# LayerNorms of the memory stage and of the second KAN stage, for three of four groups, moved one block ahead

**Profiler page.** One profiled execution on the slowest core, in us unless ns is written; L12 is line 12 of the kernel. 1 busy time (PEld: TensorE's weight loads), 2 busy tenths in 40 slices (PEclk: granted clock), 3 DMA queues, 4 the chain that ended last, 5 costly groups with the idle time before them and its releaser, 6 DMA issues. The chain is left out here.

```text
span 1801.4 us, 34622 instructions; the slowest of 8 cores (1790.7 to 1801.4 us)
## 1 busy us (share of the span) xinstructions
PE 1501.9 (83%) x12526; PEld 1118.9 (62%) x12526; DVE 1248.0 (69%) x3067; ACT 1018.0 (57%) x2494; POOL 485.7 (27%) x648
## 2 busy tenths in 40 slices
PE   4699995689998798899987886799999967876867
PEld 2366773367887797677877884444444445675657
DVE  3775885589997564799875655388888726853854
ACT  3312543468887443688884442167777734752662
POOL 1272871254542000554520002100000015302310
PEclk9798997799999899899998997779999977987888
DMA  4000100111000100210001104322222111012000
GB/s 107 24 24 18 33 4 1 39 34 36 15 10 6 39 13 6 66 32 19 10 6 33 30 19 120 110 67 60 67 62 62 38 35 48 5 51 61 20 8 15
DMA packets 42857, 65.37 MB, mean 36 GB/s; under 512 B 8426, under 2 KB 26496, under 8 KB 41024
## 3 DMA queue, kind: packets, MB, share of 16 engines
q1 hardware_dynamic: 41472, 62.04, 12.1%
q0 software_dynamic: 288, 0.79, 0.1%
q10 hardware_dynamic: 928, 0.34, 0.1%
HBM read 51.78 MB, written 8.52 MB: 33 GB/s over the span
## 5 line engine op out<-in xcount | busy, mean ns | idle before, releaser
L2274 DVE TENSOR_REDUCE ah_mpart<-ah_ps_m 128x1 f32<-128x1024 f32 x192 | 228.2, 1217 | 54.0 <-PE ah_ps_m L2314 53.9
L2235 ACT ACTIVATE ah_pm<-ah_ps_s 128x512 f32<-128x512 f32 x384 | 204.6, 597 | 59.3 <-PE ah_ps_s L2332 54.7
L1360 POOL TENSOR_TENSOR wa_turned<-wa_by_cos,wa_by_sin 128x1024 f32<-128x1024 f32 x43 | 102.2, 2378 | 286.2 <-DVE wa_by_sin L1475 286.2
L2314 PE MATMUL ah_ps_m<-ah_k_st,ah_q_st 48*128 48x512 f32 x384 | 154.1, 481 | 26.4 <-DVE ah_mpart L2274 15.0
L1411 ACT ACTIVATE wa_pr<-wa_pr,wa_nmx 128x256 f32<-128x256 f32 x336 | 167.0, 509 | 7.4 <-DVE wa_nmx L1523 5.9
L2332 PEld LDWEIGHTS ah_ps_s<-ah_q_st,ah_k_st 50*128 50x128 f32 x512 | 82.2, 190 | 94.7 <-ACT ah_pm L2235 76.4
L2332 PE MATMUL ah_ps_s<-ah_q_st,ah_k_st 50*128 50x512 f32 (+1 forms) x512 | 136.8, 378 | 3.3 <-DMA ah_q_st<-ah_m2T 1.2
L1429 ACT ACTIVATE wa_pT<-wa_ps_p 128x512 f32<-128x512 f32 x168 | 92.5, 597 | 63.1 <-PE wa_ps_p L1631 63.1
L1352 POOL TENSOR_TENSOR wa_rn<-wa_ssm,consts 128x16 f32<-128x16 f32 x43 | 126.8, 2949 | 3.6
L1631 PE MATMUL wa_ps_p<-identity,wa_pr 128*128 128x128 f32 x672 | 105.8, 295 | 22.5 <-ACT wa_pr L1420 17.5
L1517 DVE CUSTOM_DVE_ANT_0 wa_pr<-wa_ps_s,wa_mask 128x256 f32<-128x256 f32 x336 | 121.8, 419 | 3.4 <-PE wa_ps_s L1682 3.0
(11 more groups left out here) (297 smaller groups left out, 4511.0 us busy)
## 6 DMA issues: line engine op xcount, KB each, us to landing
lw_stage<-in_l_w_dram SPq DMA_DIRECT2D x36, 256.0 KB, 3.7
ah_k_st<-k_parts SPq DMA_DIRECT2D x32, 256.0 KB
lw_stage<-in_l_wqkv_dram SPq DMA_DIRECT2D x24, 256.0 KB, 3.0
wa_table_in<-in_l_table_all_dram SPq DMA_DIRECT2D x32, 128.0 KB
k_parts<-ai_parts SPq DMA_DIRECT2D x16, 256.0 KB
ah_k_st<-k_parts SPq DMA_DIRECT2D x32, 128.0 KB
ah_q_st<-q_parts SPq DMA_DIRECT2D x32, 96.0 KB
late<-inner SPq DMA_DIRECT2D x42, 63.5 KB
```

Of the source, the lines that this page charges most:

```text
L1360: nc.gpsimd.tensor_tensor(turned[:, :, :], by_cos[:, :, :], by_sin[:, :, :], ALU.add).then_inc(sum_done, 1)
L2235: nc.scalar.activation(pm[:, i % RING * COLS:(i % RING + 1) * COLS], ps_s[i % 3][:, :], ACT.Exp, scale=DF ** -0.5).then_inc(p_ready, 1)
L2274: nc.vector.reduce_max(mpart[:, u, i // 2, i % 2:i % 2 + 1], ps_m[i % 2][:, :, :].rearrange("p a k -> p (a k)"), AX_X).then_inc(max_done, 1)
L2314: mm = nc.tensor.matmul(ps_m[i // 2 % 2][:, i % 2, :], q_st[MAX_ROWS, u, t * P:(t + 1) * P].bitcast(F32R), k_st[MAX_ROWS, u, ch * COLS:(ch ...
```

**Starting point.**

| what | before |
|---|---|
| median of 3 runs | 1810.1 us (1802.57 to 1916.78) |
| profiled execution, its own time | 1803.13 us |
| span of its slowest core (core 2) | 1801.4 us |
| PE busy in the span | 1501.9 us (83%) |
| DVE (VectorE) busy | 1248.0 us (69%) |
| ACT (ScalarE) busy | 1018.0 us (57%) |
| POOL (GpSimd) busy | 485.7 us (27%) |

**Task.**

```python
x = x + 0.5 * ffn(layernorm(x), Win, bin_, W1, b1, W2, b2, Wout, bout)       # first KAN stage
x = x + memory(layernorm(x), q_w, k_w, v_w, Wq, Wk, g_w, ..., ln_g, ln_b)    # memory stage
x = x + 0.5 * ffn(layernorm(x), Win, ...)                                    # second KAN stage
x = x + 0.5 * local(layernorm(x), wqkv, ...)                                 # two layers
x = x + attention(layernorm(x), Wq, Wk, Wv, Wo, bo)
x = x + 0.5 * local(layernorm(x), wqkv, ...)

def layernorm(x, eps=1e-05):
    return (x - mean(x)) / sqrt(var(x) + eps)

def ffn(x, Win, bin_, W1, b1, W2, b2, Wout, bout):
    s = x @ Win + bin_                        # 64 features
    h = relu(s[..., None] * W1 + b1)          # 16 units a feature
    return (sum(h * W2, -1) + b2) @ Wout + bout

def memory(x, ...):       # q, k, v, gate = projections of x; rope; ranks of q and k
    # M = M * decay + (gate * k / 4) v^T ; y = q M, over the tokens
    hres = x + y @ out_w.T + out_b
    return layernorm(hres) * ln_g + ln_b
```

**Change tried.** The blocks of the first KAN stage and of the scan take the statistics, the scale and `z` of groups 0 to 2 for the next stage, as soon as the group's residual is in `x`. The block behind normalises group 3 alone. `z` of all four groups lies in the buffer of the local stages' input, `inner`, which is allocated from the start; it is no longer double-buffered in the KAN stages, and the last stage's input is written into a group's part once that group's `z` has been turned. VectorE's order in the KAN stages is altered: weighing and residual have a lag of 4 and 5 in place of 3 and 4. In `decay_memory` VectorE and GpSimd get a new order. Cut to its core:

```diff
+class NextNorm:
+    GROUPS = NG - 1
+    def __init__(self, nc, sb, S, x, z, consts):
+        self.nc, self.x, self.z, self.consts = nc, x, z, consts
+        self.ln, self.s, self.z_next = LnBuffers(sb, "next"), LnSems(S, "next_ln"), S("z_next")
+    def stats(self, dve, n, p):
+        if n < self.GROUPS:
+            ln_stats(self.nc, dve, self.ln, self.s, self.x, n, p)
...
 # token_wise_kan
-        z = sb("kan_z", [P, 2, G, D])
+        following = NextNorm(nc, sb, S, x, z, consts) if inner is None else None
+        FIRST = 0 if arrived else NextNorm.GROUPS
...
                 def normalise(n, p):
-                    wait_reuse(dve, z_turned, n, 2)
-                    ln_apply(nc, dve, ln, stats, x, z, n, p, z_ready)
+                    if n >= FIRST:
+                        ln_apply(nc, dve, ln, stats, x, z, n, p, z_ready, FIRST)
...
+                def following_stats(n, p):
+                    dve.wait_ge(x_done, n * 2 + 2)
+                    following.stats(dve, n, p)
+                def following_z(n, p):
+                    dve.wait_ge(z_turned, n + 1)
+                    following.apply(dve, n, p)
-                pipeline(NG, 2, [(0, statistics), (0, prepare), (1, normalise), (2, out_bias), (3, weigh), (4, residual)] +
-                         ([(5, enter_stats)] if enter else []))(dve)
+                pipeline(NG, 2, [(0, statistics), (0, prepare), (1, normalise), (2, out_bias), (4, weigh)] +
+                         ([(5, residual), (6, enter_stats)] if enter else
+                          [(6, following_z), (5, residual), (5, following_stats)]))(dve)
...
 # decay_memory, GpSimd
-                    pipeline(NG, 2, [(0, lambda n, p: ln_scale(nc, pool, ln, stats, consts, n, p)), (0, zeros), (1, tables),
-                                     (2, add_biases)])(pool)
+                    scale(FIRST, FIRST % 2)
+                    pipeline(NG, 2, [(1, tables), (1, zeros), (0, add_biases)])(pool)
...
 # decay_memory, VectorE
-                    pipeline(NG, 2, [(4, ranks(0)), (3, turn_qk(0)), (4, ranks(1)), (3, turn_qk(1)),
-                                     (4, ranks(2)), (3, turn_qk(2)), (4, ranks(3)), (3, turn_qk(3)),
-                                     (2, cut_z), (1, normalise), (1, cut_proj), (1, decays), (0, lambda n, p: ln_stats(nc, dve, ln, stats, x, n, p))])(dve)
+                    statistics(FIRST, FIRST % 2)
+                    cut_proj(0, 0)
+                    cut_z(0, 0)
+                    normalise(FIRST, FIRST % 2)
+                    decays(0, 0)
+                    pipeline(NG, 2, [(2, ranks(0)), (1, turn_qk(0)), (2, ranks(1)), (1, turn_qk(1)),
+                                     (2, ranks(2)), (1, turn_qk(2)), (2, ranks(3)), (1, turn_qk(3)),
+                                     (0, lambda n, p: cut_z(n, p) if after_first(n) else None)])(dve)
...
 # memory_scan, VectorE
                 pipeline(TILES, 2, [(0, part_q), (0, set_factor), (4, once_in_two(add_out)), (1, take_own), (1, make_states),
-                                    (4, once_in_two(out_stats)), (5, once_in_two(centre)), (5, once_in_two(add_ln))])(dve)
+                                    (4, once_in_two(out_stats)), (5, once_in_two(centre)), (7, once_in_group(following_z)),
+                                    (5, once_in_two(add_ln)), (6, once_in_group(following_stats))])(dve)
...
 # build
+        inner = c.enter_context(nc.sbuf_tensor("inner", [P, (NT + 1) * D], F32))
+        z = inner[:, tile_at(0):tile_at(NT)].rearrange("p (n g d) -> p n g d", n=NG, g=G)
```

More of the change, by code:

```diff
@@ L127, in __init__, with ln_stats @@
             S(f"{name}_{x}") for x in ("parts", "mean_var", "var_eps", "rstd"))
-def ln_stats(nc, dve, b, s, x, n, p):
+def ln_stats(nc, dve, b, s, x, n, p, first=0):
     for j in range(b.g):
@@ L134, in ln_stats @@
         nc.vector.bn_stats(b.parts[:, p, j, :], x[:, at:at + D]).then_inc(s.parts, 1)
-    dve.wait_ge(s.parts, n * b.g + b.g)
+    dve.wait_ge(s.parts, (n - first) * b.g + b.g)
     for j in range(b.g):
@@ L146, in ln_scale, with ln_apply, scale, apply @@
     nc.gpsimd.tensor_tensor(b.rstd[:, p, 0:g], b.var_eps[:, p, 0:g], consts[:, 0, 0:g], ALU.pow).then_inc(s.rstd, 1)
-def ln_apply(nc, dve, b, s, x, z, n, p, z_ready, slot=None):
-    dve.wait_ge(s.rstd, n + 1)
+def ln_apply(nc, dve, b, s, x, z, n, p, z_ready, first=0):
+    dve.wait_ge(s.rstd, n - first + 1)
     for j in range(b.g):
         at = (n * b.g + j) * D
-        nc.vector.tensor_scalar(z[:, p if slot is None else slot, j, :], x[:, at:at + D], b.mean_var[:, p, j, 0:1],
+        nc.vector.tensor_scalar(z[:, n, j, :], x[:, at:at + D], b.mean_var[:, p, j, 0:1],
                                 b.rstd[:, p, j:j + 1], ALU.subtract, ALU.mult).then_inc(z_ready, 1)
+class NextNorm:
[6 more added lines that the diff above has]
+            ln_stats(self.nc, dve, self.ln, self.s, self.x, n, p)
+    def scale(self, pool, n, p):
+        if n < self.GROUPS:
+            ln_scale(self.nc, pool, self.ln, self.s, self.consts, n, p)
+    def apply(self, dve, n, p):
+        if n < self.GROUPS:
+            ln_apply(self.nc, dve, self.ln, self.s, self.x, self.z, n, p, self.z_next)
 class KanWeights:
@@ L165, in __init__ @@
         sb = lambda name, shape, dt=F32: c.enter_context(nc.sbuf_tensor("kan_" + name, shape, dt))
-        sb_early = lambda name, shape, dt=F32: c_early.enter_context(nc.sbuf_tensor("kan_" + name, shape, dt))
+        sb_early = lambda name, shape, dt=F32: c_early.enter_context(nc.sbuf_tensor("kan_" + name, shape, dt, side="right"))
         NF, HID = self.NF, self.HID
@@ L185, in load, with token_wise_kan @@
             eng.dma_start(to, src).then_inc(loaded, 16)
-def token_wise_kan(nc, x, ident, kan, consts, arrived=None, loaded=None, inner=None, prefetch=None):
+def token_wise_kan(nc, x, z, ident, kan, consts, arrived=None, loaded=None, inner=None, prefetch=None):
     NF, HID, ON_PE = kan.NF, kan.HID, kan.ON_PE
@@ L234, in _, with scale @@
                     nc.gpsimd.memset(kan.b2_rows[:, :], 1.0).then_inc(cleared, 1)
-                pipeline(NG, 2, [(0, lambda n, p: ln_scale(nc, pool, ln, stats, consts, n, p))] +
-                         ([(6, lambda n, p: enter.scale(pool, n, p))] if enter else []))(pool)
+                def scale(n, p):
+                    if n >= FIRST:
+                        ln_scale(nc, pool, ln, stats, consts, n - FIRST, p)
+                pipeline(NG, 2, [(0, scale)] + ([(6, lambda n, p: enter.scale(pool, n, p))] if enter else
+                                                [(6, lambda n, p: following.scale(pool, n, p))]))(pool)
             @block.vector
@@ L293, in statistics @@
                         dve.wait_ge(arrived[n], 16)
-                    ln_stats(nc, dve, ln, stats, x, n, p)
+                    if n >= FIRST:
+                        ln_stats(nc, dve, ln, stats, x, n, p, FIRST)
                 def enter_stats(n, p):
@@ L337, in cut_bias, with enter_inner @@
                     nc.scalar.activation(kan.bias_high[32:33, :], kan.bias_row[32:33, :], ACT.Identity).then_inc(bias_high, 1)
+                def enter_inner(n, p):
+                    act.wait_ge(z_turned, n + 1)
+                    enter.apply(act, n, p)
                 pipeline(NG, 2, [(2, turned), (3, relus(0, HID)), (2, cut_bias)] +
-                         ([(7, lambda n, p: enter.apply(act, n, p))] if enter else []))(act)
+                         ([(7, enter_inner)] if enter else []))(act)
             @block.tensor
@@ L349, in turn @@
                     wait_reuse(pe, zT_ready, n, 1, KD)
[L350 to L355, removed]
+                    if n >= FIRST:
+                        pe.wait_ge(z_ready, (n - FIRST) * G + G)
+                    turn_group(nc, ps_t, z, ident, n).then_inc(z_turned, 1)
                 def sum_bias(n, p):
@@ L436, with decay_memory @@
 DECAY_MIN = 1e-8
-def decay_memory(nc, x, ident, consts, w, loaded, W):
+def decay_memory(nc, x, z, ident, consts, w, loaded, W):
     DH = 16
@@ L452, in decay_memory @@
         decay = sb("decay", [P, 2 * B])
-        z = sb("z", [P, NG, G, D])
         powers = sb("powers", [P, 2, CL + 8])
@@ L474, in decay_memory @@
             ps_t, ps_q, ps_r, ps_v, = ps("pt", KD), ps("pq", 2), ps("pr", 2), ps("pv", 2)
+            FIRST = NextNorm.GROUPS
             S = Sems(nc)
@@ L502, in add_biases @@
                         row = lambda i: w.rows[:, i, :].unsqueeze(1).to_broadcast([P, G, D])
-                        pool.wait_ge(z_ready, n * G + G)
+                        if n >= FIRST:
+                            pool.wait_ge(z_ready, (n - FIRST) * G + G)
                         xs = x[:, n * G * D:(n + 1) * G * D].rearrange("p (g d) -> p g d", d=D)
@@ L550, in _, with decays @@
                         nc.scalar.activation(proj_cut[0][:, k, :, :], w.proj[:, k, :, :], ACT.Identity).then_inc(proj_high, 1)
-                    nc.scalar.activation(decay[:, :], cols[:, 2:2 + 2 * B], ACT.Sigmoid).then_inc(decay_a, 1)
```

(42 more changed lines are left out.)

**Estimate beforehand.** Short blocks running through the engines in turn were taken as the bound, TensorE only mid-projections, VectorE in the scan. Terms 9 + 14.5 + 3 - 11 = 15.5 us off about 1806 us; forecast 1789 us, range 1776 to 1803 us.

**Outcome.** New time over old: 0.9916, so faster.

The changed kernel takes 1788.4 us (median of 8 runs, 1782.7 to 1792.5) where the kernel before takes 1803.4 us (median of 8 runs): a ratio of 0.9916, 95% interval 0.9896 to 0.9937. The forecast was 1789 us. Ratios are taken from the executions in which neither die ran at a lower granted clock than the other, so that one of 1916.8 us of the kernel before is left out of them.

What follows compares the result with a forecast made beforehand.

Steps and rivals of the forecast that it cites:

- The hole in the KAN stages: Second KAN stage: weighing one lag later ends VectorE's 8.4 us idle wait, ScalarE's relus set the pace; 10 us off.
- z ready at the start of the second KAN stage: Second KAN stage: statistics and scaling ahead of the first turn go; 4.5 us off.
- Start of the memory stage: First projection, 13.9 us after the first statistics, needs only some 5.5 us with z there; 9 us off.
- First KAN stage: Hole of 8.0 us goes, 9.4 us of statistics and z come in on VectorE, partly in idle time; net 3 us off.
- The scan: Two groups' norms fall into VectorE's busy middle at 5 us each, the third into the tail at 1 us; 11 us added.
- The other side: VectorE limits scan and first KAN stage, each z takes 6 us or more, second stage's hole moves; about 1814 us.

**Why the prediction was right, and where it was not.**

The time was forecast at 1789 us and came out at 1788.4 us. The main cause of the 15 us is not what gives the change its name. It is VectorE's order in the two KAN stages: with the weighing and the residual each one lag later (and the statistics for the local stages' input behind them), and nothing else changed, the kernel took 0.9899 of the time before (0.9871 to 0.9927), as much as the full change (0.9916). With the norms made ahead and the old order it took 1.0017 (0.9988 to 1.0045), no gain.

That the time came out within 1 us is in part luck. The steps of the forecast add up to 15.5 us, and the same stages, as medians of the cores, give 10.0 us (the local stages begin 11.7 us earlier): the second KAN stage was forecast 2.8 us too fast, the first 2.2 us and the scan 0.5 us. Point by point:

- **The hole in the KAN stages: right mechanism, too large a size in the second one.** The prediction read that VectorE scaled the fourth group behind the first weighing, that TensorE's turn of that group waited for it, and that the second group's products stood behind the turn, and took 10 us off the second stage for closing it. The order alone takes 7.4 us off that stage (61.2 to 53.8 us) and 5.8 us off the first (62.8 to 57.0 us). The second group's weighing then waits 2.58 us where it waited 8.40 us; the forecast had let the wait go altogether, and its 10 us are more than the 8.4 us of the wait that it had read.
- **z ready at the start of the second KAN stage: right.** 4.5 us were forecast. With the norms taken out of the scan again the stage took 53.7 us and not 49.5 us, so they bring 4.2 us there.
- **Start of the memory stage: right.** 9 us were forecast for a z that is there when the projections begin; the projections' block took 94.2 us before and 85.2 us in each of the four kernels with its norms ahead, and 94.3 us in the one without.
- **First KAN stage: mis-sized.** The sum was 3 us off: the hole of 8.0 us against 9.4 us of added statistics and z, in part in idle time. The order alone takes 5.8 us off; with the norms on top the stage is back at 62.0 us. The norms cost 5.0 us there (7.1 us in the old order, 62.8 to 69.9 us), and 0.8 us is left, inside the spread of the cores (59.1 to 63.8 us).
- **The scan: the sum held, and its mechanism failed.** 11 us were forecast, 11.5 us came. The step said that z, beside a busy GpSimd, takes over 4 us, so 5 us a group. It took 1.79, 1.65 and 1.38 us for the three groups. The three norms together made VectorE 9.5 us busier over the scan (98.3 and 107.8 us on the slowest cores), but at most some 4 us of it came through to the scan's length, as the run named below shows. With the scale and z each one tile later, the same instructions, the scan took 121.1 us and not 128.2 us: 7.1 us went with this wait and its clock, and 2 to 4 us are left for the added work (the scan took 116.7 us before, and 118.8 us with the norms taken out of it again). The right sum came by luck, of two errors that cancel: the added work was priced too high, and the wait was left out. The Trainium skill, "TensorE: Matmul & The Clock Gate", section "What's actually happening", says that the gated clock has these two levels and goes to the lower one after idle time; on this the traces agree (64 products took 2.01 us before the idle time and 3.69 us behind it).
- **The other side.** The forecast's way to a slower kernel, about 1814 us, was that VectorE becomes the first KAN stage's limit, that each z in the scan takes 6 us or more, and that the hole in the second KAN stage moves. No z in the scan took so long. But with the norms made ahead and VectorE's old order the kernel is no faster than before (1806.9 us, a ratio of 1.0017 with 1 inside its interval). By stages it loses 7.1 us in the first KAN stage and 11.9 us in the scan, and wins 9.0 us in the projections and 5.6 us in the second KAN stage, together 4.4 us lost. The hole stays there, a wait of 7.02 us in the second KAN stage. The new order is what kept the change off this.

So the norms moved ahead are a trade at a loss or at par: added to the new order they change the four stages by +5.0, -9.1, +10.8 and -4.3 us, together +2.4 us. By the runs of whole kernels it cannot be told whether they cost anything, as 0.9899 and 0.9916 have overlapping intervals. That the kernel without the norms in the scan, or with the later scale, is faster than the change is likewise open by whole times (0.9899 and 0.9898), though their stages' sums are 320.0 and 319.2 us against 324.9 us.

**What to carry to other kernels.**

When a change does two things, an order and a move of work, measure the order alone: here a few numbers in a list of lags were worth all of it. A wait that ends at an in-order engine is closed by what stands before the awaited instruction on that engine; less work elsewhere did not close it here. Work put into a loop from elsewhere needs slack on every engine that it crosses: place the consumer at least one step behind its producer, as a helper engine that waits gives everything behind it out late. Here TensorE paid for the idle time a second time, in its clock.

**What the runs showed of the hardware that was not expected.**

- An idle time of TensorE of 2.29 us in the scan's middle was followed by a granted clock of 0.50 in the stretch from 225 to 230 us; it is back at 1.00 in the stretch from 235 us. In the kernel before the clock is 1.00 on all eight cores from 190 to 250 us, in the changed one 0.86 to 0.91 on all eight. In the kernel with the scale one tile later an idle time of 1.71 us was followed by a clock of 0.66 from 240 to 245 us on core 2, and one of 1.69 us by a clock of 1.00 on core 7, so the length of the idle time alone does not tell it.
- z of one group, four instructions, took 1.35 us beside nothing but GpSimd's small scale of 128x4, 4.61 us beside three memsets in a row (1.81, 0.96 and 0.95 us), 5.25 us beside two GpSimd additions of 1024 elements (2.36 and 2.42 us), and 1.65 to 1.79 us beside GpSimd products of some 0.4 us each, though GpSimd was as good as always busy there. So GpSimd's busy share does not price it. Beside the memsets one of the four instructions took 3.65 us and the median 0.40 us, so the length of a single GpSimd instruction does not price it alone either; no run varied it. The Trainium skill, "GPSIMD Engine Reference", section "Specifications", says that GpSimd shares its SBUF interfaces with VectorE, with contention for some of VectorE's instructions; the 4.61 and 5.25 us agree with that.
- It goes the other way too. Beside VectorE's two-input subtraction of the weights (69.72 to 72.05 us), GpSimd's small scale took 1.02 and 1.86 us in the changed kernel, where the same two instructions took 0.20 and 1.01 us before:

```profile
69.95 1.02 POOL L144 TENSOR_TENSOR mem_mem_ln_ve<-mem_mem_ln_mv,consts 128x4 f32<-128x4 f32 x1 [6.21 <-DVE mem_mem_ln_mv L137]
71.05 1.86 POOL L146 TENSOR_TENSOR mem_mem_ln_rstd<-mem_mem_ln_ve,consts 128x4 f32<-128x4 f32 x1
72.88 2.36 POOL L549 TENSOR_TENSOR x_tiles<-x_tiles,mem_rows 128x1024 f32<-128x1024 f32 x1
75.20 2.42 POOL L551 TENSOR_TENSOR inner<-inner,mem_rows 128x1024 f32<-128x1024 f32 x1
```
